# Patches and features of images 1 to 7 made among image 0's tiles

**Trace summary.** The page is one execution under the profiler, slowest core; times in us unless marked ns, Lnnn a source line. Parts: engine busy times, 40 slices in busy tenths (PEclk is TensorE's granted clock), DMA queues, the critical chain, the costliest instruction groups (busy, mean ns, idle before and its releaser), DMA issues.

```text
span 10779.5 us, 112421 instructions
## 1 busy us (share of the span) xinstructions
PE 6437.7 (60%) x37220; PEld 4624.6 (43%) x37220; DVE 6267.3 (58%) x14835; ACT 3367.5 (31%) x6230; POOL 6682.2 (62%) x7064
## 2 busy tenths in 40 slices
PE   7511115577556745577557746577547745577688
PEld 5311113365335633365335633465326533465366
DVE  5444446655666567556665666656666567556323
ACT  6411112243223322233224322333223322333122
POOL 0177777775777667765777567765777567766000
PEclk8755557698768967788768967788768967788789
DMA  5422222521252122511252122411252123311210
GB/s 189 161 57 57 57 57 70 175 57 46 69 175 57 49 59 75 163 54 48 70 174 57 48 67 89 143 54 47 70 175 58 48 67 109 122 52 49 92 44 5
DMA packets 551349, 892.85 MB, mean 83 GB/s; under 512 B 147200, under 2 KB 275456, under 8 KB 548748
## 3 DMA queue, kind: packets, MB, share of 16 engines
q0 software_dynamic: 225792, 462.87, 15.4%
q1 hardware_dynamic: 323864, 410.41, 11.4%
q10 hardware_dynamic: 1152, 12.85, 0.3%
HBM read 788.29 MB, written 97.26 MB: 82 GB/s over the span
## 4 chain that ended last, share of the span: by engine, by line
POOL 36%; PE 23%; DVE 18%; issue 13%; ACT 5%; DMA 1%; SPq 0%; DVEq 0%; ACTq 0%; POOLq 0%
POOL got L646 36%; PE bank L779 8%; DVE samp L1227 7%; PE bank L768 4%; DVE got L1225 4%; PE bank L962 4%; PE bank L709 2%; DVE xt L1437 2%; PE bank L770 1%; ACT L1108 1%; ACT wide L1108 1%; PE bank L656 1%; ACT hT L994 1%; ACT L994 0%; PE back_bank L699 0%
## 5 line engine op out<-in xcount | busy, mean ns | idle before, releaser
L646 POOL DMA_INDIRECT got<-patch_table,idx x7056 | 6677.0, 946 | 2823.9 <-issue 2129.4
L779 PE MATMUL bank<-rows,wide 112*112 112x129 f32 x12544 | 1764.4, 286 | 372.6 <-ACT wide L1108 372.1
L779 PEld LDWEIGHTS bank<-rows,wide 112*112 112x112 f32 x12544 | 1646.5, 186 | 701.2 <-ACT wide L1108 474.6
L1227 DVE TENSOR_REDUCE samp<-got 128x128 f32<-128x4608 f32 x196 | 1549.8, 7907 | 6.8
L1225 DVE TENSOR_TENSOR got<-got,front_bank 128x4608 f32<-128x4608 f32 x196 | 969.7, 4947 | 659.1 <-DMA got<-patch_table,idx 657.9
L768 PE MATMUL bank<-flat 128*112 128x448 f16 x4704 | 1203.0, 365 | 11.9 <-issue 11.2
L1108 ACT ACTIVATE wide<-bank 112x448 f32<-112x448 f32 x1568 | 810.2, 543 | 1206.3 <-PE bank L770 1202.4
L1437 DVE SCALAR_TENSOR_TENSOR xt<-bank,share,xt 112x128 f32<-112x128 f32 x1792 | 627.5, 350 | 704.4 <-PE bank L962 656.7
L962 PE MATMUL bank<-c_r_w,u4T 128*112 128x512 f32 x896 | 572.4, 725 | 481.6 <-DVE xt L1437 321.1
L672 PE MATMUL front_bank<-c_w_om,featT 128*128 128x108 f32 x392 | 109.4, 372 | 1041.0 <-DVE got L1225 791.6
L985 ACT COPY sampT<-back_bank 128x128 f32<-128x128 f32 x196 | 51.6, 263 | 2073.8 <-PE back_bank L682 2073.8
(11 more groups left out here) (232 smaller groups left out, 9978.8 us busy)
## 6 DMA issues: line engine op xcount, KB each, us to landing
ring<-in_e_w SPq DMA_DIRECT2D x1024, 256.0 KB
got<-patch_table,idx POOLq DMA_INDIRECT x7056
patch_table<-patch SPq DMA_DIRECT2D x224, 256.0 KB, 2.0
image<-in_xT SPq DMA_DIRECT2D x8, 1822.0 KB, 8.2
features<-feat ACTq DMA_DIRECT2D x8, 1568.0 KB, 8.5
featT<-features SPq DMA_DIRECT2D x196, 64.0 KB
xin<-in_x SPq DMA_DIRECT2D x196, 64.0 KB
x_dram<-x SPq DMA_DIRECT2D x196, 64.0 KB
```

Of the source, the lines that this page charges most:

```text
L646: pool.indirect_dma_start(got[:, t % 2, k], None, patch_table.rearrange("r (g c) -> (r g) c", g=GROUPS), bass.IndirectOffsetOnAxis(ap=idx[ ...
L779: mm = nc.tensor.matmul(bank[3 + a // 2][0:TT, (a % 2) * V1:(a % 2 + 1) * V1], E[:, g % 4, a * TT:(a + 1) * TT], val[:, t, :], start=(t == ...
L1227: V.tensor_reduce(samp[:].rearrange("p (g c) -> p g c", g=GROUPS), got[:, s].rearrange("p (g k) (q c) -> p g c (k q)", g=GROUPS, q=4), AX. ...
```

**Old kernel.**

| what | value |
|---|---|
| median of 3 runs | 10768.58 us |
| profiled execution, own time | 10781.32 us |
| span of its profile | 10779.5 us |
| mean granted TensorE clock | 0.764 |
| busy: TensorE, VectorE, ScalarE, GpSimd | 60%, 58%, 31%, 62% of the span |
| GpSimd gathers on the chain that ended last | 36% of the span |

**Reference program.**

```python
# first layer: a DCN block
x_proj = x @ w_in + b_in                                   # what the patch table holds
feat   = gelu(batch_norm(depthwise_conv3x3(x, dw_w) + dw_b))   # what feat_dram holds
offset, mask = feat @ w_off + b_off, softmax(feat @ w_msk + b_msk)
samp   = bilinear_sample(pad(x_proj), positions + offset)  # 4 groups x 9 points a position
y      = einsum('nghwpc,nhwgp->nhwgc', samp, mask) @ w_out + b_out
x      = x + gamma1 * layer_norm(y)
x      = x + gamma2 * layer_norm(mlp(x))
# then, image by image: 3x3 convolution and group norm, linear attention,
# a 64-expert stage with top-8 selection, attention over tokens, an 8-expert router with top 2
```

**Patch.** The first function and the barrier behind it are gone. Its work is a thread of its own (`feeds`) on the sync engine, ScalarE, TensorE and VectorE inside the one remaining block. Image 0's feed stands ahead of the first gather, at the planned clock -213 and on. Those of images 1 to 7 follow one each 140 us of planned clock, from 20 to about 1000, among image 0's tiles. They use buffers that the rest of the images uses later: the image lies in `rows`, the convolution in `wide`, the features in `sel`, the staged slices in `flat`, the patches in four slots of the weight ring, and the projection in banks 0 to 3. The first gather now waits for image 0's patches only and for the constants, which are loaded behind image 0. The fused 3x3 kernel, made at the start before, is made at the planned clock 1080 to 1115, and the rest of image 0 waits for the feeds' last use of each buffer.

```diff
-def patches_and_features(nc, io, patch_table, feat_dram):
...
-                with sp.Fori(0, N, 1) as n:
-
-                    sp.wait_ge(conv_done, n + 1)
-                    sp.dma_start(image[:], io["xT"][ds(n, 1)].rearrange("a p c -> (a p) c"))\
-                        .then_inc(image_landed, 16)
...
+def front_at(t, k):
+    return gathered_at(t - 3) + k if t else -165 + 0.2 * k
+
+
+class Feed:
+
+    def __init__(self, n):
+        self.load = 20.0 + 140 * (n - 1) if n else -225.0
+        self.begin = self.load + (20 if n else 12)
+        self.tile = 3.6 if n else 1.9
+        self.tap = 11.0 if n else 3.4
+        self.feat = self.begin + 9.3 * self.tap + (4 if n else 2)
+
+    def fill(self, i):
+        return self.begin + self.tile * i
...
+        first_names = ["dw_w", "dw_b", "bn_g", "bn_b", "bn_m", "bn_v", "eps", "w_in", "part12"]
+        names = ["w_om", "b_om", "grid", "tok_base", "row_base", "group_col", "w_out", "b_out", "ln1_g", "ln1_b", "gamma1",
+            "w_fc1", "b_fc1", "w_fc2", "b_fc2", "ln2_g", "ln2_b", "gamma2", "ident",
             "W", "conv_bias", "group_avg", "WqT", "bq_cols", "Wk", "bk", "Wv", "bv", "gate_wT", "gate_b", "first",
-            "e_b1", "e_b2", "router_w", "router_b", "iota8", "r_w", "r_b", "ones"], "c")
+            "e_b1", "e_b2", "router_w", "router_b", "iota8", "r_w", "r_b", "ones"]
+        cst = {name: sb(f"c_{name}", list(io[name].shape)) for name in first_names + names}
...
+        image = rows
+        irows = image[:, 0:WP * WP].rearrange("p (h w) -> p h w", w=WP)
+        conv3 = wide[:].rearrange("p (h w) -> p h w", w=W)
+        interior12 = xt[0:12].rearrange("p a c -> p (a c)")
+        stage = flat[:, 9 * C:9 * C + 4 * STAGE].rearrange("p (s k) -> p s k", s=4)
+        patch = ring[:, 0:4].rearrange("p s (g k c) -> p s g k c", g=GROUPS, k=4)
+        bias_in12, bias_rest, bias_picked = (ring[0:12, k] for k in (4, 5, 6))
+        bias_part = ring[0:12, 7].bitcast(BF16)[:, 0:4 * C]
+        bias_parts = ring[0:12, 7].bitcast(BF16)[:, 4 * C:8 * C]
+        inside = hb[0:12].bitcast(BF16)[:, 0:4 * P].rearrange("p (s k) -> p s k", s=4)
...
+                def feeds():
+                    def load_image(n):
+                        sp.dma_start(image[:], io["xT"][n]).then_inc(image_landed, 16)
+                    yield -300.0
+                    for name in first_names:
+                        sp.dma_start(cst[name][:], io[name]).then_inc(first_landed, 16)
+                    sp.dma_start(bias_in12, io["bias_in12"]).then_inc(first_landed, 16)
+                    sp.dma_start(interior12, io["interior12"]).then_inc(first_landed, 16)
+                    load_image(0)
+                    for name in names:
+                        sp.dma_start(cst[name][:], io[name]).then_inc(consts_landed, 16)
+                    for n in range(N):
+                        at = Feed(n)
+                        if n:
+                            yield at.load
+                            sp.wait_ge(conv_done, n)
+                            sp.wait_ge(staged, 2 * n * POS_TILES)
+                            load_image(n)
+                        stored = False
+                        for i in range(POS_TILES):
+                            if not stored and at.feat + 1 < at.fill(i + 2.6):
+                                yield at.feat + 1
+                                stored = True
+                                sp.wait_ge(feat_made, n + 1)
+                                sp.dma_start(feat_dram[:, ds(n * HW, HW)], sel[:]).then_inc(feat_stored, 16)
+                            yield at.fill(i + 2.6)
+                            sp.wait_ge(patch_copied, n * POS_TILES + i + 1)
+                            sp.dma_start(patch_table[ds((n * POS_TILES + i) * P, P), :],
+                                         patch[:, i % 4].rearrange("p g k c -> p (g k c)"))\
+                                .then_inc(patch_stored[i % 4], 16)
+                        if not stored:
+                            yield max(at.feat + 1, at.fill(POS_TILES + 1.6))
+                            sp.wait_ge(feat_made, n + 1)
+                            sp.dma_start(feat_dram[:, ds(n * HW, HW)], sel[:]).then_inc(feat_stored, 16)
...
+                        sp.wait_ge(feat_stored, 16 * (((t + 1) * P - 1) // HW + 1))
...
-                    yield -300.0
+                    yield 1080.0
...
+                            sp.wait_ge(staged, 2 * N * POS_TILES)
...
+                        if n == 0:
+                            sp.wait_ge(projected, N * POS_TILES)
+                            for s in range(4):
+                                sp.wait_ge(patch_stored[s], 16 * N * PQ)
...
+                    made = ((t + 1) * P - 1) // HW + 1
+                    table = patch_table[0:made * POS].rearrange("r (g c) -> (r g) c", g=GROUPS)
+                    if t == 0 or ((t + 1) * P - 1) // HW != (t * P - 1) // HW:
+                        for s in range(4):
+                            pool.wait_ge(patch_stored[s], 16 * PQ * (((t + 1) * P - 1) // HW + 1))
...
-                        yield gathered_at(t - 3) + 6
+                        yield front_at(t, 6)
+                        if t == 0:
+                            pe.wait_ge(consts_landed, 16 * len(names))
...
+                def feeds():
+                    for n in range(N):
+                        at = Feed(n)
+                        for i in range(POS_TILES):
+                            yield at.fill(i + 1.1)
+                            if n == i == 0:
+                                pe.wait_ge(bn_ready, 1)
+                            pe.wait_ge(staged, 2 * (n * POS_TILES + i) + 2)
+                            out = bank[i % 4]
+                            for k, step in enumerate(CORNER):
+                                nc.tensor.matmul(out[:, k * C:(k + 1) * C], stage[:, i % 4, step:step + P],
+                                                 cst["w_in"][:], start=(k == 0), stop=False, skip_group_check=True)
+                            nc.tensor.matmul(out[:], inside[:, i % 4], bias_parts, start=False, stop=True,
+                                             skip_group_check=True).then_inc(projected, 1)
...
-                    yield -290.0
+                    yield 1110.0
                     pe.wait_ge(img_landed.sem, 16)
+                    pe.wait_ge(patch_copied, N * POS_TILES)
...
+                def feeds():
+                    yield -299.0
+                    act.wait_ge(first_landed, 16 * (len(first_names) + 2))
+                    S.activation(bn_std[:], cst["bn_v"][:], ACT.Sqrt, bias=cst["eps"][:, 0:1]).then_inc(bn_root, 1)
+
+                    def fill(n, i):
+                        S.copy(stage[:, i % 4], image[:, i * P:i * P + STAGE]).then_inc(staged, 1)
+                        S.copy(inside[:, i % 4], interior12[:, i * P:(i + 1) * P]).then_inc(staged, 1)
+
+                    def copy_out(n, i):
+                        act.wait_ge(projected, n * POS_TILES + i + 1)
+                        g = n * POS_TILES + i
+                        if g >= 4:
+                            act.wait_ge(patch_stored[i % 4], 16 * (g // 4))
+                        S.copy(patch[:, i % 4].rearrange("p g k c -> p k g c"),
+                               bank[i % 4][:].rearrange("p (k g c) -> p k g c", k=4, g=GROUPS)).then_inc(patch_copied, 1)
+
+                    def feature(n, i):
+                        act.wait_ge(conv_done, n + 1)
+                        act.wait_ge(bn_ready, 1)
+                        if n:
+                            act.wait_ge(feat_stored, 16 * n)
+                        S.activation(sel[:], wide[:], ACT.Gelu, bias=bn_bias[:, 0:1], scale=bn_scale[:, 0:1])\
+                            .then_inc(feat_made, 1)
+
+                    for n in range(N):
+                        at = Feed(n)
+                        steps = [(at.fill(i), fill, i) for i in range(POS_TILES)]
+                        steps += [(at.fill(i + 2.3), copy_out, i) for i in range(POS_TILES)]
+                        steps.append((at.feat, feature, 0))
+                        for now, step, i in sorted(steps, key=lambda x: x[0]):
+                            yield now
+                            if i == 0 and step is fill:
+                                act.wait_ge(image_landed, 16 * (n + 1))
+                            step(n, i)
...
+                    for n in range(N):
+                        at = Feed(n)
+                        for k in range(9):
+                            yield at.begin + at.tap * k
+                            if k == 0:
+                                dve.wait_ge(image_landed, 16 * (n + 1))
+                                if n:
+                                    dve.wait_ge(feat_made, n)
+                            view = irows[:, k // 3:k // 3 + H, k % 3:k % 3 + W]
+                            tap = cst["dw_w"][:, k:k + 1]
+                            if k:
```

(127 more changed lines are left out.)

**After the run.** The kernel now needs 2.3% less time.

The changed kernel takes 10517.55 us, the median of 4 runs (10508.85 to 10525.79), where the kernel before took 10768.11 us in the same comparison: a ratio of 0.9767, with a 95% interval of 0.975 to 0.9784. It is faster by 250.6 us, and 77.6 us above the upper end of the forecast range. The profile after spans 10507.0 us.

A forecast was written before the change was run, and what follows sets the result against it. The prediction took GpSimd's gathers to bind image 0's tiles, so the time follows the first gather. 10769 us less 394 for the earlier start, plus 10 for lateness, gave 10385 us, range 10355 to 10440 us.

The forecast's parts named there:

- GpSimd, which issues the gathers, binds image 0's tiles: Image 0's 25 tiles: GpSimd alone binds at 1.246 us a gather; everything behind the first gather shifts with it.
- The first gather at 84 us: Kernel start: with only image 0 prepared in front, the first gather moves from 478 to 84 us, gaining 394 us.
- Moving costs little, 10 us for all: Image 0's tiles: seven images' preparation laid over them costs only 10 us, allowed for lateness in the fixed order.
- The evidence of the stretch from 1500 to 2000 us: Kernel before: at 109 GB/s and VectorE 61% busy, gathers still came at 45.1 us a tile.
- The way to a slower kernel: Image 0's tiles: in-order waits couple gathers to feeds, each tile over 16 us longer, about 10800 us; chance of slower 0.03.

**Why the prediction was wrong in size and right in direction.**

The main cause of the measured outcome is that the start of the gathers moved up by 406.5 us and that the moved convolution taps gave 155 us of it back, each by stopping a gather on GpSimd while the tap ran. With eight of every nine moved taps left out, and all other moved work in place, the kernel took 10365.0 us where it took 10517.6.

**GpSimd, which issues the gathers, binds image 0's tiles, so the time follows the first gather: right.** The last gather starts earlier by the 406.5 us less what was given back, and the 808 us behind it did not change.

**The first gather at 84 us: too late by 12 us.** It came at 71.7 us, for 478.2 us in the kernel before. Image 0's taps were through at 45.5 us where the prediction had 53, and the indices of the first tile were computed by 66 us; the last patch store was what it waited for. This miss was luck for the forecast: with the first gather at 84 us the time would have lain 12 us further above the range.

**Moving costs little, 10 us for all, since TensorE and ScalarE stay under half busy and VectorE at some 70%: this is the step that failed.** It priced the taps by VectorE's own time and by the slack of its reductions. Both were right as far as they went: VectorE was 58% busy from 100 to 1100 us, and in image 0's tiles GpSimd waited for no reduction. What was left out is that a tap stops the engine that sets the pace. The gather issued during a tap of 3.48 us ended 0.82 us after it and lasted 3.5 us instead of 0.94. The 63 moved taps lengthened the gathers by 155.2 us in sum, 2.46 us a tap on the mean, and that stands where the prediction had 10. The Trainium skill, "SBUF — State Buffer", section "Who interferes with whom", says that a VectorE instruction with two inputs in SBUF contends with a GpSimd instruction that reads SBUF. The trace agrees: a tap reads image and accumulator from SBUF, and a gather reads its indices there.

**The evidence of the stretch from 1500 to 2000 us was read too widely.** In the kernel before, VectorE was 61% busy there at 109 GB/s of traffic and a tile still took 45.1 us, from which the prediction took it that a busier VectorE and more traffic would not slow the gathers. The traffic half of that held: with only one tap of nine made for images 1 to 7, the stretch from 100 to 1100 us moved 130 GB/s, and gathers still took 0.953 us. The VectorE half did not carry over, since a busy share does not tell what the operations read. With 63 operations of a tap's size added to the kernel before, the time was 10928.5 us with both tensor inputs in SBUF and 10763.5 us with one of them in PSUM, beside 10770.7 us without them. The long operations that recur among the tiles of the kernel before have one tensor input from PSUM (`front_bank`, the multiply of 4.95 us) or only one at all (the reduction of 7.9 us); its groups from 700 to 1100 us:

```profile
L1227 DVE TENSOR_REDUCE samp<-got 128x128 f32<-128x4608 f32 x9 | 70.7, 7854 | 0.3
L1225 DVE TENSOR_TENSOR got<-got,front_bank 128x4608 f32<-128x4608 f32 x9 | 44.6, 4954 | 124.1 <-DMA got<-patch_table,idx 124.1
```

**The way to a slower kernel, each tile 16 us longer by coupled waits in the fixed order, did not come.** A tile of 36 gathers took 1000 / 692 * 36 = 52.0 us from 100 to 1100 us, 7.1 us more than the 44.9 of the kernel before, and the longer gathers make nearly all of it: 36 * (789.43/692 - 0.944) = 7.1 us. GpSimd's waits hold no new one after the first gather.

With the taps' cost put in, the sum closes: 10768.1 - 406.5 + 155.2 = 10516.8 us, where the median is 10517.6. The two profiled executions close as well, with the 21.9 us by which their waits for reductions differ: 10781.3 - 406.5 + 155.2 - 21.9 = 10508.1 us for 10508.9.

**What to carry to other kernels.**

Before work is laid beside an engine that sets the pace, ask not only how busy the receiving engine is but what each moved operation reads and what the pacing engine reads at the same time. In this kernel a gather on GpSimd loses about 2.6 us to each VectorE operation of 3.5 us with two tensor inputs in SBUF, and nothing to one as long with an input in PSUM. Where such an operation has to stand there, cutting it into pieces loses less: with each tap in four strips of about 1 us the kernel took 10413.6 us where whole taps took 10517.6, though VectorE worked longer for them. Other lengths of strip were not tried.

**What the runs showed of the hardware.**

A one-input multiply from SBUF to SBUF stops the gathers too: in the kernel with only the first tap of nine for images 1 to 7, seven of them, of 1.88 us on the mean, left gathers 9.4 us longer in sum, 1.3 us each. Four of these gathers had already run for 0.1 to 0.3 us when the multiply began, and ended 0.12 or 0.13 us after it; gathers that ran when a tap with two inputs began, and that no operation before it held, took 0.94 to 1.05 us. So the two kinds of operation may stop a gather at different points of its work; no run here settles that. At 3136 elements in 1.88 us it makes 1.7 elements a ns, where a tap makes 0.9. The Trainium skill, "SBUF — State Buffer", section "Who interferes with whom", counts multiplies of this kind among those that can take the ports shared with GpSimd in a faster mode, and says that a reduction never does on trn2; the 7.93 us reduction beside gathers of 0.94 us agrees.

For taps with two inputs the stop is one-sided here: they lasted 3.48 us on the mean whether they met a gather (3.476 us in the changed kernel) or none (3.485 us in the kernel before), so the gather did all the waiting. For the multiplies it is not quite: one in the changed kernel and one in the kernel with a single tap, each begun some 0.5 us after a gather, took 2.03 and 2.09 us for the median of 1.84, and those two gathers kept their 0.94 us.
